# A two-layer recurrent and feed-forward kernel: an eight-slot ring of gathered rows, shared index columns and packed table words in the expert stage

### What does this kernel compute?

```python
def _moe(x2d, Wg, Wu, Wd, cw):
    g = jnp.einsum('th,ehi->eti', x2d, Wg)
    u = jnp.einsum('th,ehi->eti', x2d, Wu)
    a = jax.nn.silu(g) * u * cw.T[:, :, None]
    return jnp.einsum('eti,eih->th', a, Wd)
w, sel = _routing(x, gate_w)          # softmax weights of the 4 best of 32 experts
cw_large = zeros((T, 32)).at[rows, sel].add(w)
cw_small = zeros((T, 16)).at[rows, sel // 2].add(w)
large = _moe(x, Wg, Wu, Wd, cw_large)       # 32 experts, 512 x 192
small = _moe(x, cWg, cWu, cWd, cw_small)    # 16 shared chunks, 512 x 128
x = x + large + 0.05 * small
```

### What was edited?

The ring of gathered rows has eight slots in place of four, and a gather is issued nine tiles ahead. One index column per tile, in a ring of sixteen written ten tiles ahead, serves gather and addition; the second copy (`e_target`) goes. The tables are packed by a few small matmuls: one word holds the list column of tile t + 10 and the new-expert flag of tile t, and one holds the next-expert numbers for the three weight parts and the expert of tile t + 1, so GpSimd, ScalarE and VectorE each load one word per tile and take it apart with register arithmetic. VectorE copies the row weight after the low halves, not before, and the count of finished low halves now rises with that copy. Loops are unrolled by 8 tiles (16 on GpSimd) in place of 4, and run to tile 64 without tests in place of 32.

```diff
@@ -48,6 +48,8 @@
 ROW = C + E
 SMALL_SCALE = 0.05
 LISTED = TOKENS * K // P + E
+FULL = TOKENS * K // P
+XC = 10
...
@@ -839,9 +841,15 @@
             pe.wait_ge(counted, 1)
             nc.tensor.matmul(ps_c, S["ones"][:], before[:, 0, :], start=True, stop=True).then_inc(counted, 1)
             pe.wait_ge(tabled, 1)
-            for k in range(4):
-                last = nc.tensor.transpose(ps_tab[0:1, k * P:(k + 1) * P], tab[:, k:k + 1], S["ident"][:])
-            last.then_inc(tab_turned, 1)
+            nc.tensor.transpose(ps_tab[0:1, 0:P], tab[:, 0:1], S["ident"][:])
+            slots = ps_tab[0:1, P:2 * P]
+            nc.tensor.matmul(slots, tab[:, 1:2], S["ident"][:], start=True, stop=False)
+            nc.tensor.matmul(slots[:, XC:P], tab[:, 3:4], S["ident"][:, 0:P - XC], start=False, stop=True)
+            word = ps_tab[0:1, 2 * P:3 * P]
+            nc.tensor.matmul(word, tab[:, 2:3], S["ident"][:], start=True, stop=False)
+            nc.tensor.matmul(word[:, 1:P], tab[:, 4:5], S["ident"][:, 0:P - 1], start=False, stop=False)
+            nc.tensor.matmul(word[:, 2:P], tab[:, 5:6], S["ident"][:, 0:P - 2], start=False, stop=False)
+            nc.tensor.matmul(word[:, 0:P - 1], tab[:, 6:7], S["ident"][:, 1:P], start=False, stop=True).then_inc(tab_turned, 1)
 
         @block.scalar
...
@@ -1212,9 +1220,12 @@
             v.tensor_scalar(valid[:], tab[:, 0:1], float(E - 3), None, ALU.is_le)
             then(v.tensor_scalar(within[:], within[:], float(JT - 1), None, ALU.min))
             then(v.scalar_tensor_tensor(out=tab[:, 1:2], in0=past[:], scalar=float(JT), in1=within[:], op0=ALU.mult, op1=ALU.add))
-            v.tensor_scalar(tab[:, 1:2], tab[:, 1:2], float(E * JT), None, ALU.min)
+            v.tensor_scalar(tab[:, 1:2], tab[:, 1:2], float(E * JT), 32.0, ALU.min, ALU.mult)
             then(v.tensor_tensor(valid[:], valid[:], first[:], ALU.mult))
-            v.scalar_tensor_tensor(out=tab[:, 2:3], in0=tab[:, 0:1], scalar=2.0, in1=valid[:], op0=ALU.add, op1=ALU.mult).then_inc(tabled, 1)
+            v.tensor_scalar(tab[:, 6:7], tab[:, 0:1], float(E * E * E), None, ALU.mult)
+            then(v.scalar_tensor_tensor(out=tab[:, 2:3], in0=tab[:, 0:1], scalar=2.0, in1=valid[:], op0=ALU.add, op1=ALU.mult))
+            v.tensor_scalar(tab[:, 4:5], tab[:, 2:3], float(E), None, ALU.mult)
+            v.tensor_scalar(tab[:, 5:6], tab[:, 2:3], float(E * E), None, ALU.mult).then_inc(tabled, 1)
 
             dve.wait_ge(exp_done, 1)
...
@@ -1252,6 +1263,8 @@
         STAGES = 3
         REST = LARGE - P
         XS = 4
+        XG = 8
+        XI = 16
 
...
@@ -1262,10 +1275,9 @@
         st_d = sb("e_stage_down", [P, STAGES, 2, C], F32)
         st_sgu = sb("e_stage_small_gate_up", [P, 2, 2, CT, SMALL], F32)
         st_sd = sb("e_stage_small_down", [P, 2, C], F32)
-        idx = sb("e_index", [P, XS], U32)
-        to = sb("e_target", [P, XS], U32)
+        idx = sb("e_index", [P, XI], U32)
         flat = S["x"][:].rearrange("p a c -> p (a c)")
-        x = flat[:, XS * C:XS * (C + ROW)].rearrange("p (a c) -> p a c", a=XS)
+        x = flat[:, XS * C:XS * C + XG * ROW].rearrange("p (a c) -> p a c", a=XG)
         weight = sb("e_row_weight", [P, 2], F32)
         xh = sb("e_rows_T_high", [P, 2, CT * P], F32R)
...
@@ -1314,30 +1325,38 @@
         def steps(eng, step):
 
 
-            end = look(eng, S["tile_end"], 0, E, LISTED)
+            end = look(eng, S["tile_end"], 0, FULL, LISTED)
             step(0, 0, prev=False, older=False)
             step(0, 1, older=False)
-            for n in range(2, XS):
+            for n in range(2, XG):
                 step(0, n)
-            with eng.Fori(1, E // XS) as four:
-                for n in range(XS):
-                    step(four, n)
-            with eng.Fori(E // XS, LISTED // XS) as four:
-                for n in range(0, XS, 2):
-                    with eng.If(end > four * XS + n):
+            with eng.Fori(1, FULL // XG) as eight:
+                for n in range(XG):
+                    step(eight, n)
+            with eng.Fori(FULL // XG, LISTED // XG) as eight:
+                for n in range(0, XG, 2):
+                    with eng.If(end > eight * XG + n):
                         for par in range(2):
-                            step(four, n + par)
+                            step(eight, n + par)
             step(end // XS, 0, t=end, nxt=False, mid=False)
             step(end // XS, 1, t=end + 1, nxt=False, mid=False, prev=False)
             return end
 
         GATE, UP, DOWN = range(3)
 
-        def called_for(eng, t, prepare, part):
-
-            n = look(eng, S["tile_next"], t, 0, E - 1)
+        def word_of(eng, t):
+
+            return look(eng, S["tile_word"], t, 0, E ** 4 - 1)
+
+        def called_for(eng, word, t, prepare, part):
+
+            n = (word // E ** part) % E
             with eng.If(n > 0):
                 prepare(n, part, t)
+
+        def expert_after(word):
...
@@ -1409,61 +1428,75 @@
         def _(pool):
             pool.sem_inc(indexed, LEAD)
 
-            pool.sem_inc(targeted, LEAD)
             for n in range(XS):
                 here = slice(n * (P // XS), (n + 1) * (P // XS))
                 nc.gpsimd.dma_start(S["out"][TOKENS:TOKENS + P, :][here, :].rearrange("p (a c) -> p a c", a=4),
                                     S["zrow"][here, 0:P].unsqueeze(1).to_broadcast([P // XS, 4, P]).bitcast(F32)).then_inc(added[n], 16)
 
+            def index(t, n):
+
+                word = look(pool, S["tile_slots"], t, 0, E * JT * 32 + 16)
+                nc.gpsimd.tensor_copy(idx[:, n:n + 1], S["list"][:, bass.ds(word // 32, 1)]).then_inc(indexed, 1)
+                return word % 32
+
             def gather(t, n):
-                c = look(pool, S["tile_col"], t, 0, E * JT)
-                pool.wait_ge(xl_done, done(t - XS + 1))
-                nc.gpsimd.tensor_copy(idx[:, n:n + 1], S["list"][:, bass.ds(c, 1)]).then_inc(indexed, 1)
                 pool.wait_ge(indexed, done(t + 1))
+                if isinstance(t, int) and XS < t <= XG:
+                    pool.wait_ge(xl_done, done(t - XS - 1))
+                elif not isinstance(t, int) or t > XG:
+                    pool.wait_ge(xl_done, done(t - XG + 1))
                 pool.sem_inc(index_ready, 1)
-                nc.gpsimd.indirect_dma_start(x[:, n, :], None, S["rows"], bass.IndirectOffsetOnAxis(idx[:, n:n + 1], 0),
-                                             bounds_check=TOKENS + P - 1).then_inc(gathered[n], 16)
-
-            def add(four, n):
-
-                t = four * XS + n
-                c = look(pool, S["tile_col"], t, 0, E * JT)
-                new_expert = look(pool, S["tile_first"], t, 0, 16)
-                pool.wait_ge(added[n], four * 16 + 16)
-                nc.gpsimd.tensor_copy(to[:, n:n + 1], S["list"][:, bass.ds(c, 1)]).then_inc(targeted, 1)
-                pool.wait_ge(targeted, done(t + 1))
+                nc.gpsimd.indirect_dma_start(x[:, n % XG, :], None, S["rows"], bass.IndirectOffsetOnAxis(idx[:, n % XI:n % XI + 1], 0),
+                                             bounds_check=TOKENS + P - 1).then_inc(gathered[n % XG], 16)
+
+            def add(sixteen, n, new_expert):
+
+                t, slot, turn = sixteen * XI + n, n % XS, sixteen * (XI // XS) + n // XS
+                pool.wait_ge(added[slot], turn * 16 + 16)
                 pool.wait_ge(y_done, done(t + 1))
                 for back in range(1, XS):
-                    if not isinstance(four, int) or four or n >= back:
-                        pool.wait_ge(added[(n - back) % XS], (four + (n - back) // XS) * 16 + 16 + new_expert)
+                    if not isinstance(sixteen, int) or sixteen or n >= back:
+                        pool.wait_ge(added[(n - back) % XS],
+                                     (sixteen * (XI // XS) + (n - back) // XS) * 16 + 16 + new_expert)
                 pool.sem_inc(target_ready, 1)
-                nc.gpsimd.indirect_dma_start(S["out"], bass.IndirectOffsetOnAxis(to[:, n:n + 1], 0), y[:, n, :], None,
+                nc.gpsimd.indirect_dma_start(S["out"], bass.IndirectOffsetOnAxis(idx[:, n:n + 1], 0), y[:, slot, :], None,
                                              bounds_check=TOKENS + P - 1, oob_is_err=True,
-                                             compute_op=ALU.add).then_inc(added[n], 16)
-
-            end = look(pool, S["tile_end"], 0, E, LISTED)
+                                             compute_op=ALU.add).then_inc(added[slot], 16)
+
+            def step(sixteen, n, more=None):
+
+                t = sixteen * XI + n
+                if not isinstance(sixteen, int) or t + XC >= XI:
+                    back = n + XC - XI
+                    pool.wait_ge(added[back % XS], (sixteen * (XI // XS) + back // XS) * 16 + 32)
+                new_expert = index(t + XC, (n + XC) % XI)
+                if more is None:
+                    gather(t + XG + 1, n + XG + 1)
+                else:
```

(123 more changed lines are left out.)

### What does the profiler show before the change?

One profiled execution on the slowest core, in us unless ns is written; L12 is line 12 of the kernel. 1 busy time (PEld: TensorE's weight loads), 2 busy tenths in 40 slices (PEclk: granted clock), 3 DMA queues, 4 the chain that ended last, 5 costly groups with the idle time before them and its releaser, 6 DMA issues.

```text
span 1075.0 us, 27163 instructions
## 1 busy us (share of the span) xinstructions
PE 920.7 (86%) x6016; PEld 770.8 (72%) x6017; DVE 766.5 (71%) x1597; ACT 684.4 (64%) x1196; POOL 629.7 (59%) x660
## 2 busy tenths in 40 slices
PE   4998688847899999973399999999899998899994
PEld 4998687833455555542389989898899987898883
DVE  6999699936999999985463664737467567556761
ACT  3988688976888888861554554736356456455741
POOL 3689799853467787774435545554455444455343
PEclk9999899978999999986699999999999999999998
DMA  6445443113101011111995695767768869878543
GB/s 198 158 162 175 140 138 121 59 47 131 40 30 41 30 41 41 40 40 38 285 285 97 139 246 120 191 146 170 198 136 217 207 147 256 204 159 212 122 80 49
DMA packets 107492, 143.51 MB, mean 133 GB/s; under 512 B 14848, under 2 KB 64896, under 8 KB 107296
## 3 DMA queue, kind: packets, MB, share of 16 engines
q1 hardware_dynamic: 87248, 98.88, 29.4%
q0 software_dynamic: 20176, 43.84, 20.8%
HBM read 112.22 MB, written 30.46 MB: 133 GB/s over the span
## 4 chain that ended last, share of the span: by engine, by line
PE 23%; DMA 12%; issue 6%; POOLq 2%; DVEq 2%; POOL 2%; DVE 1%; SPq 1%; ACTq 1%; ACT 1%
DMA out<-s_x,e_target 7%; DMA s_x<-rows,e_index 3%; PE ps_e_gate L1488 2%; PE ps_e_gate L1489 2%; PE ps_e_gate L1490 2%; PE ps_e_up L1488 2%; PE ps_e_up L1489 2%; PE ps_e_up L1490 2%; PE ps_rows_T L1479 2%; POOLq L1312 2%; DMA e_stage_gate_up<-in_L_ffn_Wu 2%; PE ps_e_out L1490 2%; PE ps_e_out L1489 2%; PE ps_e_out L1488 2%; PE ps_hidden_T L1515 1%
## 5 line engine op out<-in xcount | busy, mean ns | idle before, releaser
L1440 POOL DMA_INDIRECT out<-s_x,e_target x80 | 131.5, 1644 | 178.5 <-issue 113.1
L1424 POOL DMA_INDIRECT s_x<-rows,e_index x81 | 92.6, 1144 | 74.9 <-POOL e_index L1421 70.9
L1488 PE MATMUL ps_e_gate<-e_gate_up_high,e_rows_T_high 128*128 x320 | 115.5, 361 | 0.0
L1587 ACT ACTIVATE s_x<-ps_e_out 128x512 f32<-128x512 f32 (+1 forms) x80 | 47.3, 592 | 95.2 <-PE ps_e_out L1493 91.4
L973 POOL DMA_INDIRECT lists<-token_of,place x64 | 78.2, 1222 | 49.9 <-DVE place L1108 34.3
L960 POOL TENSOR_TENSOR hidden_ln<-hidden,s_ln 128x512 f32<-128x512 f32 x64 | 83.6, 1316 | 39.0 <-DVE hidden L1040 23.2
L1489 PE MATMUL ps_e_gate<-e_gate_up_low,e_rows_T_high 128*128 x320 | 101.3, 317 | 0.0
L1488 PE MATMUL ps_e_up<-e_gate_up_high,e_rows_T_high 128*128 x320 | 99.5, 311 | 1.9 <-DVE e_gate_up_low L1606 1.7
L1490 PE MATMUL ps_e_gate<-e_gate_up_high,e_rows_T_low 128*128 x320 | 101.0, 316 | 0.0
L1490 PE MATMUL ps_e_up<-e_gate_up_high,e_rows_T_low 128*128 x320 | 98.8, 309 | 0.0
L1489 PE MATMUL ps_e_up<-e_gate_up_low,e_rows_T_high 128*128 x320 | 98.8, 309 | 0.0
(11 more groups left out here) (217 smaller groups left out, 3108.7 us busy)
## 6 DMA issues: line engine op xcount, KB each, us to landing
e_stage_gate_up<-in_L_ffn_Wg SPq DMA_DIRECT2D x32, 384.0 KB, 5.8
e_stage_gate_up<-in_L_ffn_Wu SPq DMA_DIRECT2D x32, 384.0 KB, 6.7
s_x<-in_gate_T SPq DMA_DIRECT2D x16, 512.0 KB, 5.2
s_x<-in_up_T SPq DMA_DIRECT2D x16, 512.0 KB, 5.3
s_x<-in_down_T SPq DMA_DIRECT2D x16, 512.0 KB, 4.8
e_stage_down<-in_L_ffn_Wd SPq DMA_DIRECT2D x32, 256.0 KB, 4.0
e_stage_down<-in_L_ffn_Wd SPq DMA_DIRECT2D x64, 128.0 KB, 5.1
key<-in_side_T SPq DMA_DIRECT2D x16, 256.0 KB, 5.5
```

What stands on the lines that cost most here:

```text
L1424: nc.gpsimd.indirect_dma_start(x[:, n, :], None, S["rows"], bass.IndirectOffsetOnAxis(idx[:, n:n + 1], 0), bounds_check=TOKENS + P - 1).th ...
L1440: nc.gpsimd.indirect_dma_start(S["out"], bass.IndirectOffsetOnAxis(to[:, n:n + 1], 0), y[:, n, :], None, bounds_check=TOKENS + P - 1, oob_ ...
L1488: nc.tensor.matmul(out, lhs_hi[:, at], rhs_hi(k), start=(k == 0), stop=False)
```

### How fast was the old version?

| what | before |
|---|---|
| median of 3 runs (lowest, highest) | 1075.08 us (1069.38, 1079.47) |
| the profiled execution: its time, its span | 1076.7 us, 1075.0 us |
| mean granted TensorE clock | 0.953 of full speed |
| busy over the whole span: PE, DVE, ACT, POOL | 920.7, 766.5, 684.4, 629.7 us |
| chain that ended last, by engine | PE 23%, DMA 12%, issue 6%, POOLq 2%, DVEq 2%, POOL 2% |
| longest landings on that chain by line | out<-s_x,e_target 7%, s_x<-rows,e_index 3% |
| gathers: count, mean of one issue | x81, 1144 ns |
| additions: count, mean of one issue | x80, 1644 ns |
| matmuls of ps_e_gate, one line of three | x320, 316 to 361 ns each |

### Faster or slower?

New time over old: 1.0122, so slower.

The changed kernel takes 1088.56 us (median of 4 runs, 1087.42 to 1089.45) beside 1076.48 us for the kernel before: ratio 1.0122, 95% interval 1.0086 to 1.0159. It is slower by 12.1 us; 15 us less was forecast, with a range of 1046 to 1075. The profiled execution took 1087.42 us, its span is 1085.7 us, the mean clock 0.942.

The account below looks back on a forecast made before the run. The prediction took TensorE to bound the expert stage, with only its starving to win back: 18 - 3 + 2 - 2 = 15 us off, giving 1060 us, with a range of 1046 to 1075.

Parts of the forecast that it names:

- tiles that no longer starve: Expert stage: eight later TensorE waits for gathered rows, 13.2 us in all, go with the ring of eight, worth some 18 us.
- GpSimd's lighter work: Shared index and packed words take work off the engines and may give a little of 9.1 us of low-row waits: 2 us.
- a new wait on the output ring: Expert stage: additions stay serial and the output ring keeps four slots, so part of the starving returns there: 3 us lost.
- a crowded start: Start of the stage: nine gathers go out in place of five while DMA engines are already 0.84 busy: 2 us lost.
- TensorE bounds the stage: Expert stage: TensorE is busy 49.84 of 50 us between 550 and 600 us; the change removes none of its products.
- the longer loops cost nothing in the likeliest case: Loops of the expert stage: the forecast sum held no term for instruction supply in the doubled, longer loops.
- the sentence on the other side: Strongest way to no gain: early gathers delay weights, longer loops stall, some 8 us each, starving moves to output ring; about 1080 us.

### Why was the prediction wrong?

The prediction was 1060 us, 15 us under the kernel before: some 18 us from tiles that no longer starve, 2 from GpSimd's lighter work, less 3 for a new wait on the output ring and 2 for a crowded start. The measured time is 1088.56 us, 12.1 us over the kernel before.

- **That TensorE bounds the stage and its starving for gathered rows goes: right.** Waits for gathered rows beyond the first tile's were 13.2 us in eight pieces before and are none after; from 900 to 950 us TensorE did 319 products in place of 275, at clock 1.00 in place of 0.97.
- **That this is worth 18 us: undersized.** With the change in place, but loops of four tiles on ScalarE and VectorE, the kernel took 1052.41 us, 27.2 us under the kernel before. Between TensorE's 9th and 80th tile the kernel before lost 32.8 us against the 6.16 us of an undisturbed tile (470.2 us for 71 tiles), and this one 6.8 us, 26.0 less. The prediction priced a starved stretch at 1.4 times its wait. Three stops give about 1.5: the tile with a wait of 3.49 us took 9.82 us and the next, with no wait, 7.80, together 5.3 us too many; waits of 3.01 and 3.46 us cost 4.6 and 5.3 in the same way. By that the waits of 13.2 us cost 20, not 26; how the gain divides between the ring, the index and the words was not measured.
- **That packed words and a lighter GpSimd give 2 us of the waits for the low rows: not in the changed kernel.** TensorE waited 9.1 us for VectorE's low halves before and 16.9 us for the row weight that now stands behind them; with short loops on ScalarE and VectorE it was 7.2 us, 1.9 less than before, so the size fits where the loops do not halt.
- **That starving would return as a wait for an output slot, 3 us: it did not.** ScalarE's waits for an addition were 3.0 us before, no such wait shows after, and one of 3.7 us with the loops ended at tile 80. GpSimd's waits for additions rose from 50.1 to 88.6 us, but TensorE's waits name none of them.
- **That nine early gathers cost 2 us at the start: not to be told.** The ninth tile began at 573.45 us, 1.5 us later than before, but it began anywhere from 570.43 to 576.49 us in three kernels with the ring of four, and from 573.13 to 577.52 us in five with the ring of eight.
- **That the longer loops cost nothing in the likeliest case: this is the step that failed, and the main cause of the loss.** The sum had no term for them; they stood only in the sentence on the other side, with "some 8 us". They cost 36 us: the changed kernel took 1088.56 us, and with loops of four tiles on ScalarE and VectorE 1052.41 (39 us when each is taken against the kernel before as it ran beside it, 12.1 us over and 27.2 under). Some 26 of the 36 are the empty rounds after the last tile, shown by ending all loops at tile 80, the last tile of this input (1062.93 us). There ScalarE stands still eight times for 1.86 to 3.27 us, 19.1 us in all, VectorE steps over its eight tests in the same stretch, and behind the last addition GpSimd takes 7.4 us for its own eight, while packets of instructions arrive. The remaining 10.5 us are put down to halts inside the rounds, such as 5.91 us of VectorE between its low halves and the row weight of one tile, behind which TensorE waited 4.49 us. That it is the size of the code was shown without changing the work: in short loops, never-run instructions behind a test that is never true, which bring the bodies to 320 to 363 instructions, took the time to 1127.91 us, beside 1050.52 with a single instruction behind the same test.

By the traces the 71 tiles in the middle of the stage took 14.7 us less than before and its end 24.0 us more. That the middle comes so close to the 15 us forecast is luck: it is a gain of 26 us, put at 18, less the halts inside the rounds, put at nothing.

The Trainium skill, "Runtime: NRT & Kernel Launch", section "Instruction fetch mechanics", says that most engines hold 32 KiB of instructions, refilled in blocks of 256 instructions, and that a taken branch to code outside this window stalls the engine until the block is fetched. The traces agree in kind: 16 packets of about 8 KB came in 19 us while ScalarE and VectorE stood at their branches, and a halt in such a chain took 1.86 to 4.39 us. From the block size that this page of the Trainium skill states one would infer that a loop body that lies in three blocks is fetched anew in every round; where the blocks of these programs lie, no run here shows. Bodies of 168 to 227 instructions on ScalarE and VectorE ran without such halts here and bodies of 320 to 452 with them; the sizes between were not run. The Trainium skill, "Advanced Engine Details and Errata", section "ISA Cache", gives TensorE 128 KB, and TensorE indeed ran bodies of 578 and 611 instructions in a kernel that fetched 48 packets, beside 39 for the kernel before.

What stays open: why GpSimd, with nearly the same loop of sixteen tiles, took 7.4 us over its eight last tests in the changed kernel and 1.7 us in the one with short loops on the other engines, so that size alone does not settle it there; how ScalarE and VectorE share the 10.5 us inside the rounds; and loops of four tiles on TensorE, which were not tried.

### What carries over to other kernels?

Before unrolling a loop that holds branches, count the compiled instructions of its body on each engine: here about 200 on ScalarE and VectorE showed no such halts, and 320 or more cost up to 77 us of 1050 in a kernel that did the same work. A loop to a fixed bound with tests for the real end pays for every empty round, and pays most where its body is long, right where nothing hides it; let it end near the data. In the profile the sign is "issue" in the chain between branches, with the instruction queue's packets counted over the same stretch; the chain names one engine, so look whether another stands still beside it.

### What did the hardware show beyond this?

Code that is never executed is not free: 28 instructions behind a test that is never true, four times in each loop body on two engines, made the kernel 7% slower (1050.52 to 1127.91 us), while the tests alone cost nothing that could be seen (1050.52 beside 1052.41 us). And a stop of TensorE cost about half as much again as its wait: 3.49 us waited, 5.3 us lost over two tiles of 6.16 us.
